# Start-up and tail of a two-layer interaction kernel: four banks for the weight transposes, later top-layer loads, earlier top products

### What does this kernel compute?

```python
e = jnp.stack([tbl_0[ids[:, 0]], ..., tbl_31[ids[:, 31]]], axis=1)   # (512, 32, 64)

def _cin_layer(h, x0, W, b):
    z = jnp.einsum('bhd,bmd->bhmd', h, x0).reshape(bsz, H * M, d)
    out = jnp.einsum('bcd,oc->bod', z, W) + b[None, :, None]
    return jax.nn.relu(out)

out0 = _cin_layer(e, e, W0, b0)              # W0 (128, 32*32)
next_hidden, direct0 = out0[:, :64, :], out0[:, 64:, :]
direct1 = _cin_layer(next_hidden, e, W1, b1) # W1 (128, 64*32)
z = jnp.sum(jnp.concatenate([direct0, direct1], axis=1), axis=-1)    # (512, 192)
h = jnp.concatenate([z, dense_ctx], axis=1)                          # (512, 208)
h = jnp.maximum(h @ W_top1 + b_top1, 0.0)    # W_top1 (208, 512)
h = jnp.maximum(h @ W_top2 + b_top2, 0.0)    # W_top2 (512, 256)
y = h @ W_top3                               # (512, 1)
```

### Which lines change?

Five things are changed. The transposes of W1 go into four PSUM banks, two groups of columns per bank, with one semaphore step for each bank, where before two banks took one group each in turns. ScalarE converts all eight groups before it copies x of tile 0. The dense input is transposed into a half of out0, and TensorE waits for the converted W1 only before layer 1's first products. The offsets are loaded from ScalarE's queue in place of SyncE's. The top-layer weights and biases are loaded in step 64, behind the last hid copies, where before it was step 1; the four products with zA run in the last step, ahead of the split products of the last tile, into other banks.

```diff
--- before.py
+++ after.py
@@ -113,9 +113,14 @@
         f0 = pb("f0", [P, N])
         f1 = pb("f1", [P, 2, N])
         zv4 = pb("zv4", [P, N])
-        mlp1 = [f1[:, 0, :], f1[:, 1, :], out1[:, 0, :], out1[:, 1, :]]
-        mlp2 = [f0[:, :], zv4[:, :]]
-        mlp3 = out0[0:1, 0, :]
+        wbanks = [out1[:, 0, :], out1[:, 1, :], f1[:, 0, :], f1[:, 1, :]]
+        mlp1 = [out0[:, 0, :], out0[:, 1, :], f0[:, :], zv4[:, :]]
+        mlp2 = [f1[:, 0, :], f1[:, 1, :]]
+        mlp3 = out1[0:1, 0, :]
+
+        def w_of(j):
+
+            return wbanks[j // 2][:, j % 2 * 2 * P:(j % 2 + 1) * 2 * P]
 
         idx_in = sem("idx_in")
         idx_ready = sem("idx_ready")
@@ -180,7 +185,6 @@
         @block.sync
         def _(sp):
             sp.dma_start(idx[:, :], ids).then_inc(idx_in, 16)
-            sp.dma_start(off[:, :], offsets).then_inc(idx_in, 16)
             sp.dma_start(w0, W0).then_inc(w_in, 16)
             sp.dma_start(ident[:, :], eye).then_inc(c_in, 16)
             sp.dma_start(w1, W1).then_inc(c_in, 16)
@@ -246,7 +250,7 @@
                     load1(i + (1 - LAG), model + 1 - LAG)
                 if 0 <= model - 1 < TILES:
                     copies(i - 1, model - 1)
-                if model == 1:
+                if model == TILES:
                     sp.wait_ge(zeroed, 2)
                     sp.dma_start(wtA[0:ND, :], Wt1[3 * H:3 * H + ND, :]).then_inc(m_in, 16)
                     sp.dma_start(wtA[H:P, :], Wt1[0:H, :]).then_inc(m_in, 16)
@@ -303,6 +307,7 @@
 
         @block.scalar
         def _(act):
+            act.dma_start(off[:, :], offsets).then_inc(idx_in, 16)
             act.dma_start(b0_sb[:, :], b0.rearrange("(o a) -> o a", a=1)).then_inc(b_in, 16)
             act.dma_start(b1_sb[:, :], b1.rearrange("(o a) -> o a", a=1)).then_inc(b_in, 16)
             act.dma_start(dense_sb[:, :, :], dense.rearrange("(g p) n -> p g n", p=P)).then_inc(b_in, 16)
@@ -317,12 +322,12 @@
             nc.scalar.activation(w0x[:, :, :], f1[:, 0, :].rearrange("p (c n) -> p c n", n=P), ACT.Copy).then_inc(w_hi_done, 1)
             act.wait_ge(transposed, 2)
             nc.scalar.activation(w04[:, :], f1[:, 1, 0:P], ACT.Copy).then_inc(w_hi_done, 1)
-            fixed0(0, 0)
             for j in range(C1):
-                act.wait_ge(transposed, 3 + j)
-                src = out1[:, j % 2, 0:2 * P].rearrange("p (c n) -> p c n", n=P)
+                act.wait_ge(transposed, 3 + j // 2)
+                src = w_of(j).rearrange("p (c n) -> p c n", n=P)
                 dst = w1x[:, j, :, :] if j < NE else w1_hi[:, j - NE, :, :]
                 nc.scalar.activation(dst, src, ACT.Copy).then_inc(w_hi_done, 1)
+            fixed0(0, 0)
             act.wait_ge(b_in, 16 * 3)
 
             def fixed1(t, model):
@@ -422,13 +427,13 @@
             last.then_inc(w0s_done, 1)
 
             for j in range(NE, C1):
-                dve.wait_ge(w_hi_done, 3 + j)
-                src = out1[:, j % 2, 0:2 * P].rearrange("p (c n) -> p c n", n=P)
+                dve.wait_ge(w_hi_done, 4 + j // 2 * 2)
+                src = w_of(j).rearrange("p (c n) -> p c n", n=P)
                 nc.vector.tensor_tensor(w1_lo[:, j - NE, :, :], src, w1_hi[:, j - NE, :, :].bitcast(F32),
                                         ALU.subtract).then_inc(w_lo_done, 1)
             dve.wait_ge(dense_t_done, 1)
             dve.wait_ge(zeroed, 2)
-            nc.vector.tensor_copy(zA[0:ND, :], out1[0:ND, 0, :]).then_inc(dense_done, 1)
+            nc.vector.tensor_copy(zA[0:ND, :], out0[0:ND, 1, :]).then_inc(dense_done, 1)
 
             def body(i, model):
                 if model < TILES:
@@ -478,23 +483,24 @@
             last.then_inc(transposed, 1)
             pe.wait_ge(w0s_done, 2)
             nc.tensor.transpose(f1[:, 1, 0:P], w04_flat, ident[:, :]).then_inc(transposed, 1)
-            for j in range(C1):
-                if j >= 2:
-                    pe.wait_ge(w_hi_done, 1 + j)
-                    if j - 2 >= NE:
-                        pe.wait_ge(w_lo_done, j - 1 - NE)
-                for half in range(2):
-                    last = nc.tensor.transpose(out1[:, j % 2, half * P:(half + 1) * P],
-                                               w1[:, half * R * F + j:(half + 1) * R * F:C1], ident[:, :])
+            for n in range(C1 // 2):
+                if n >= 2:
+                    pe.wait_ge(w_hi_done, n - 1)
+                for j in (2 * n, 2 * n + 1):
+                    for half in range(2):
+                        last = nc.tensor.transpose(w_of(j)[:, half * P:(half + 1) * P],
+                                                   w1[:, half * R * F + j:(half + 1) * R * F:C1], ident[:, :])
                 last.then_inc(transposed, 1)
-            pe.wait_ge(w_hi_done, 2 + C1)
-            pe.wait_ge(w_lo_done, NS)
             pe.wait_ge(b_in, 16 * 3)
             for g in range(BG):
-                last = nc.tensor.transpose(out1[0:ND, 0, g * P:(g + 1) * P], dense_sb[:, g, :], ident[:, :])
+                last = nc.tensor.transpose(out0[0:ND, 1, g * P:(g + 1) * P], dense_sb[:, g, :], ident[:, :])
             last.then_inc(dense_t_done, 1)
 
             def pairs0(i, model):
+                if model == 0:
+                    pe.wait_ge(w_hi_done, 2)
+                if model == 1:
+                    pe.wait_ge(dense_done, 1)
                 if model > 1:
                     pe.wait_ge(hid_done, i - 1)
                     pe.wait_ge(sum0_done, i - 1)
@@ -511,7 +517,8 @@
 
             def exact1(t, model):
                 if model == 0:
-                    pe.wait_ge(dense_done, 1)
+                    pe.wait_ge(w_hi_done, 2 + C1)
+                    pe.wait_ge(w_lo_done, NS)
                 if model > 1:
                     pe.wait_ge(sum1_done, t - 1)
                 for j in range(NE):
@@ -538,16 +545,18 @@
                     exact1(i - LAG, model - LAG)
                 if model < TILES:
                     rest0(i, model)
+                if model == STEPS - 1:
+                    pe.wait_ge(m_in, 16 * 7)
+                    pe.wait_ge(sum0_done, TILES)
+                    for k in range(K1):
+                        nc.tensor.matmul(mlp1[k], wtA[:, k * P:(k + 1) * P], zA[:, :], start=True, stop=False)
                 if model >= LAG:
                     split1(i - LAG, model - LAG)
 
             steps(pe, body)
 
-            pe.wait_ge(m_in, 16 * 7)
-            pe.wait_ge(sum0_done, TILES)
             pe.wait_ge(sum1_done, TILES)
             for k in range(K1):
-                nc.tensor.matmul(mlp1[k], wtA[:, k * P:(k + 1) * P], zA[:, :], start=True, stop=False)
                 nc.tensor.matmul(mlp1[k], wtB[:, k * P:(k + 1) * P], zB[:, :], start=False, stop=True).then_inc(m1_done, 1)
             for j in range(K2):
                 for k in range(K1):
```

### What does the profiler show before the change?

The page is one execution under the profiler, slowest core; times in us unless marked ns, Lnnn a source line. Parts: engine busy times, 40 slices in busy tenths (PEclk is TensorE's granted clock), DMA queues, the critical chain, the costliest instruction groups (busy, mean ns, idle before and its releaser), DMA issues.

```text
span 1076.2 us, 15854 instructions
## 1 busy us (share of the span) xinstructions
PE 1042.7 (97%) x3325; PEld 628.3 (58%) x3325; DVE 836.5 (78%) x813; ACT 806.7 (75%) x2642; POOL 886.5 (82%) x514
## 2 busy tenths in 40 slices
PE   3789999999999999999999999999999999999997
PEld 1355665566566566556656656655665665665563
DVE  3687877787788888878878877887887887788660
ACT  2468777877887787788778778778877877877772
POOL 4199889888988988898898898889889889887871
PEclk9999999999999999999999999999999999999999
DMA  6998888888888888888888888888888888888510
GB/s 195 345 371 293 282 256 287 299 258 271 306 259 267 292 281 264 281 300 253 276 304 265 263 290 284 266 276 302 259 267 304 262 267 290 286 258 275 183 20 0
DMA packets 89425, 283.92 MB, mean 264 GB/s; under 512 B 12401, under 2 KB 29553, under 8 KB 64706
## 3 DMA queue, kind: packets, MB, share of 16 engines
q1 hardware_dynamic: 84498, 279.52, 78.4%
q0 software_dynamic: 4096, 4.20, 1.4%
q10 hardware_dynamic: 816, 0.03, 0.0%
HBM read 241.77 MB, written 8.39 MB: 232 GB/s over the span
## 4 chain that ended last, share of the span: by engine, by line
PE 92%; POOL 2%; ACT 2%; DMA 2%; SPq 1%; DVE 1%; issue 1%; POOLq 0%; DVEq 0%; ACTq 0%
PE out L530 39%; PE out L520 29%; PE out L504 20%; POOL z_lo L290 2%; PE out L510 1%; DMA x<-x_dram 1%; ACT z_hi L357 1%; ACT junk L349 0%; SPq L257 0%; PE f L555 0%; PE zv L555 0%; DMA off<-in_offsets 0%; DMA emb<-in_tables,idx 0%; POOL emb L272 0%; PE out L487 0%
## 5 line engine op out<-in xcount | busy, mean ns | idle before, releaser
L290 POOL TENSOR_TENSOR z_lo<-z,z_hi 128x1024 fp32r<-128x1024 f32 x320 | 753.9, 2385 | 129.7 <-ACT z_hi L357 128.7
L357 ACT ACTIVATE z_hi<-z 128x1024 fp32r<-128x1024 f32 x320 | 326.7, 1069 | 80.9 <-DVE z L465 76.8
L465 DVE TENSOR_TENSOR z<-s,f 128x1024 f32<-128x1024 f32 x320 | 372.9, 1215 | 1.9
L520 PE MATMUL out<-z1x,w1x 128*128 128x512 f32 x768 | 341.8, 595 | 4.1 <-DVE z1x L465 4.1
L465 DVE TENSOR_TENSOR z1x<-s,f 128x1024 f32<-128x1024 f32 x192 | 225.4, 1218 | 114.8 <-ACT f L332 102.3
L530 PE MATMUL out<-z_hi,w_hi 128*128 128x512 f32 x640 | 255.3, 399 | 4.4 <-POOL z_lo L290 4.3
L520 PEld LDWEIGHTS out<-z1x,w1x 128*128 128x128 f32 x768 | 146.4, 191 | 188.5 <-issue 187.1
L530 PE MATMUL out<-z_lo,w_hi 128*128 128x512 f32 x640 | 253.7, 396 | 0.0
L530 PE MATMUL out<-z_hi,w_lo 128*128 128x512 f32 x640 | 253.5, 396 | 0.0
L504 PE MATMUL out<-z,w0x 128*128 128x512 f32 x512 | 232.6, 597 | 4.3 <-DVE z L441 2.8
L441 DVE TENSOR_TENSOR z<-s,f 128x1024 f32<-128x1024 f32 x128 | 154.9, 1219 | 72.4 <-PE out L504 68.9
(11 more groups left out here) (57 smaller groups left out, 300.9 us busy)
## 6 DMA issues: line engine op xcount, KB each, us to landing
s<-x_dram SPq DMA_DIRECT2D x192, 1024.0 KB, 8.6
hid<-hid SPq DMA_DIRECT2D x128, 256.0 KB
x<-x_dram SPq DMA_DIRECT2D x64, 256.0 KB, 4.0
s<-x_dram SPq DMA_DIRECT2D x64, 256.0 KB, 7.2
x_dram<-emb SPq DMA_DIRECT2D x64, 128.0 KB
emb<-in_tables,idx_now POOLq DMA_INDIRECT x120, 6.3
z<-in_L_rec_W SPq DMA_DIRECT2D x1, 1024.0 KB, 6.7
z<-in_L_rec_W SPq DMA_DIRECT2D x1, 512.0 KB, 5.0
```

Of the source, the lines that this page charges most:

```text
L290: nc.gpsimd.tensor_tensor(z1_lo[:, k, :, :], z1[:, k, :, :], z1_hi[:, k, :, :].bitcast(F32), ALU.subtract).then_inc(lo1_done, 1)
L357: nc.scalar.activation(z1_hi[:, k, :, :], z1[:, k, :, :], ACT.Copy).then_inc(hi1_done, 1)
L465: nc.vector.tensor_tensor(dst, s1[:, mt % 2, j, :].unsqueeze(1).broadcast_to([P, 2, N]), f1[:, :, :], ALU.mult).then_inc(mult1_done, 1)
L520: last = nc.tensor.matmul(out1[:, model % 2, :], w1x[:, j, h, :], z1x[:, j, h, :], start=(j == 0 and h == 0), stop=False)
```

### How long did it take before?

| | before |
|---|---|
| median of 3 runs | 1079.69 us (1077.93 to 1081.83) |
| the profiled execution's own time | 1078.01 us |
| its span | 1076.2 us |
| granted TensorE clock, mean over the span | 0.997 |
| PE busy | 1042.7 us (97%) |
| POOL busy | 886.5 us (82%) |
| DVE busy | 836.5 us (78%) |
| ACT busy | 806.7 us (75%) |
| DMA, mean | 264 GB/s |
| share of TensorE (PE) in the chain that ended last | 92% |

### Did it help?

The kernel needs nearly the same time, 0.27% less.

| | before | after |
|---|---|---|
| median | 1078.89 us (16 runs, 1077.50 to 1081.83) | 1075.80 us (16 runs, 1074.91 to 1077.28) |
| ratio | | 0.9973, 95% interval 0.9965 to 0.9981 |
| the profiled execution's own time | 1078.01 us | 1075.02 us |
| its span | 1076.2 us | 1073.2 us |
| PE busy | 1042.7 us | 1042.0 us |

The changed kernel is 2.9 us faster by the ratio (2.1 to 3.8 us), where 7 us were forecast. TensorE's work is the same (1042.7 and 1042.0 us), so most of the 3.0 us between the two spans is idle time that went away at the two ends.

The account below looks back on a forecast made before the run. TensorE is never short of work in steady state, so only start-up and tail can change: 3.5 + 3.5 = 7 us, from 1079.7 to 1072.7 us, expected between 1067.5 and 1077 us.

Parts of the forecast that it names:

- the tail's wait: Tail: four zA products, 3.7 us, move before the last split products, where TensorE waits for GpSimd's z_lo; 3.5 us gained.
- the weights' term: Start-up, wait for hid copies: 0.95 MB of top-layer weights no longer share the DMA engines, about 2.4 us gained.
- The prediction's other step in the tail: Tail: top-layer weights, issued after the last hid copies at 1024, land by about 1036, before TensorE needs them near 1041.
- the next limit: Start-up: with the copy to zA about 5 us sooner, the embeddings' first load limits next.
- The rival of the prediction: Start-up: 3.25 MB of next loads delay hid some 4 us, giving about 1080 us; within 0.3% had chance 0.13.
- the prediction's smaller term: Start-up, wait for the hid copies: earlier issue shortens it by about 1 us.

### Why was the prediction right in direction, and wrong in the tail's wait and the weights' term?

The forecast was 7 us of gain, 3.5 from the start-up and 3.5 from the tail. Measured were 2.9 us (ratio 0.9973, interval 0.9965 to 0.9981), by the two profiles 1.1 us from the tail and 1.9 us from the start-up. The direction was right, both halves were too large, and the time lay inside the stated range of 1067.5 to 1077 us, near its slow end. A ratio of 0.9973 is a change of less than 0.3%, to which the prediction had given a chance of 0.13.

**The main cause of the smaller gain: in the tail TensorE was hardly waiting where the products were put.** The prediction said that the four products with zA (layer 0's sums; 3.43 us of work) would hide in TensorE's wait for GpSimd's low parts of the last tile, since the first of the five is ready only near 1044.4 us and TensorE would come to this place near 1041. That step failed: it left out the last tile's exact products, which TensorE runs first. The chain of waits before named GpSimd there, and a chain names the one engine that ended last, not the idle time of the others. By TensorE's own timeline it worked on the last tile's exact products until 1047.3 us, when two of the five low parts were done, and it caught up with GpSimd only for the last part. It had 8.2 us for the 7.0 us of split products, a slack of 1.2 us, so 1.2 of the 3.43 us were hidden and some 2.2 us were only moved. From TensorE's last layer-0 products to the end the tail went from 61.8 to 60.7 us, a gain of 1.1. With the products alone put back behind the last sums it was 61.9 us again. With the products put where TensorE did stand idle, in the 2.5 us of ScalarE's last sums, it was 58.9 us, and that kernel took 1073.3 us. The prediction's other step in the tail was right: the late top-layer weights were there when TensorE came to the products at 1045.6 us.

**In the start-up the mechanism was right up to the copies of hid, and the term for the top-layer weights was wrong.** That the transposes and conversions of layer 1's weights end earlier was right and even larger than said (the copy to zA moved by 7.7 us, not by 5), and so was the next limit, the first load of tile 0: VectorE's products from it start 3.0 us earlier. Also right was that the copies of hid (layer 0's lower half) keep most of that from the end, since f1, ScalarE's copy of them that layer 1 begins with, moved by only 1.9 us, and TensorE's first uninterrupted work follows f1 by 21.1 us in both profiles (42.41 to 63.51, 40.48 to 61.61). Wrong was what sets their landing. The prediction took 2.4 of its 3.5 us of start-up gain from the 0.95 MB of top-layer weights that leave this stretch. With those loads put back into step 1, f1 came at 41.21 us, amid the 40.48 to 42.24 of four kernels without them; and with the start-up of before and the weights moved to the late place, f1 stayed at 42.48 us against 42.41. The weights are issued behind the hid copies, and what is issued behind does not delay them: with the next 3.5 MB of loads (the prediction had counted 3.25) held back as well until hid had landed, f1 was no earlier (42.24 us). The bytes ahead do: in a kernel that leaves out 1.5 MB of layer 1's first tile, so that this tile's values are not right, f1 came at 36.01 us and the time fell by another 4.4 us.

Those bytes are queued from the moment when tile 1's loads can be issued, and the change does not set that moment: 21.74 and 21.39 us in the two kernels with the old start-up, 20.80 in the changed kernel's profile, 21.47 to 21.95 in five further kernels with the new one. What the change adds is that the loads of tile 2 and of layer 1 follow sooner, as VectorE is done with tile 0 sooner: tile 2's came 4.6 and 4.9 us behind tile 1's with the old start-up and 2.6 to 2.9 us behind them with the new one.

Luck has a part in the 1.9 us: 0.9 of them are tile 1's loads, which began early in this one profile. Over the three profiles with the new start-up and its loads unaltered, TensorE's last layer-0 products begin at 1012.47, 1013.16 and 1013.83 us, with the old start-up at 1014.37 and 1014.49, which is 1.3 us on average. By time it is 1.9 us, twice, but with wide intervals: 0.8 to 3.2 us for the kernel with only the products put back, against before; and about 0 to 4 us between the kernel before with late loads and well-placed zA products (1075.3 us, ratio 0.9958) and the same with the new start-up (1073.3 us, 0.9940). So the start-up gave 1 to 2 us, and the prediction's smaller term, about 1 us from earlier issue, is what is left of its 3.5. That this comes from the sooner loads alone is argued from the order of issue; no run changed only that.

The Trainium skill, "DMA: Bandwidth & Descriptors", section "Queues, rings and completion order", states that on each DMA engine the descriptors of an issuing engine's queue are consumed in ring order, though completion is not first-in, first-out for an issuing engine's DMAs. The traces here agree with the order: holding back 3.5 MB of later loads didn't make hid land earlier than 42.2 us, and 1.5 MB less ahead of it did (36.0 us). It doesn't account for the last stretch before 42.2 us, which ran at 12 to 95 GB/s with few engines still at work.

**The rival of the prediction did not come about.** It was that the loads of the following tiles, now issued while hid is under way, delay it by some 4 us and eat the gain. They are issued early (from 32.6 us), and they do no harm that can be seen: with them held back the kernel took 1076.3 us, against 1075.8.

### What carries over to other kernels?

Work that is moved ahead saves only what it fills of the idle time of its own engine, so read that engine's timeline at the new place, with its waits, and not the chain's entry, which names whoever ended last: here the chain showed GpSimd for nearly 12 us, and TensorE had 1.2 us to spare, while 2.5 us stood open a few instructions further on. In the full queue of this start-up a transfer waited for the bytes issued ahead of it (1.5 MB less brought it 4.5 to 6.2 us forward) and not for those behind (3.5 MB less brought nothing), so look at what precedes it first. Follow an earlier start from wait to wait until one of them does not move (here 7.7, 3.0, 2.5, 1.9 us, and of the last 0.9 by luck), before counting it.

### What did the runs show of the hardware?

**The clock after the last sums.** TensorE stands idle for 2.6 us while ScalarE sums the last tile. With the zA products ahead of the split products it had been busy without a gap before that; in one of four profiles with this tail, the changed kernel's, the zB products then ran at the full clock of 2.4 GHz (3.7 us), and in the other three partly or almost wholly at the lower level of 1.2 GHz: 5.2, 5.4 and 6.8 us. In the kernel before and in the one with the products put back, TensorE waited 0.7 us for the last low part and then 2.65 us for the sums, and the clock stayed full. So the same idle time is followed by a drop in some executions and not in others, and what decides it stays open. For the 5.4 us, the windows of the kernel with the held loads (PE busy, clock, DMA share, GB/s):
```profile
1060.00:1062.00 2.00, 1.11 (x3) 1.00 0.00 0
1062.00:1064.00 2.00, 2.00 (x4) 0.52 0.00 0
```
The tails of the four (60.7, 62.3, 62.4 and 63.8 us) differ by no more than this. In both profiles in which the zA products fill the idle time the clock stayed full, and the zB products took 3.4 us. The Trainium skill, "TensorE: Matmul & The Clock Gate", section "What's actually happening", says that the array's clock is gated by how busy it has been of late; the three drops behind this idle time agree with that.

Whether this is also why filling the gap brought more by time than its trace shows stays open. Against the kernel that differs only in the place of these products, with them behind the sums, it brought 4.5 us by the ratios (0.9940, 0.9982) and 2.9 us by the two tails; the intervals allow 2.7 to 6.4 us, so the 1.6 us left over may be noise. A drop costs about that on average in the four profiles (0, 1.5, 1.7 and 3.1 us), but the profiles of the two kernels with the products behind the sums show none. The mean granted clock of the timed executions, which is all that is on record of them, gives the idea little support: of 25 executions of the kernel before, the 9 at a clock of 0.997 took 1079.2 us on average and the 12 at 0.995 took 1079.1; only the 3 at 0.994 were slower, with 1081.1.

**How much a start-up varies.** With the same start-up up to the issue of the hid copies, f1 came between 40.48 and 42.24 us in five kernels. Most of this is there when tile 1's loads begin (20.80 to 21.95 us): from then to f1 it took 19.4 to 19.9 us in four of them and 20.7 in the one that holds loads back, and 20.7 and 21.1 us in the two with the old start-up. TensorE's last layer-0 products began 0.5 to 1.9 us earlier than before in four of them (1012.47 to 1013.83 against 1014.37), and 0.4 us later in the one that holds loads back. A single pair of profiles is no measure of a start-up gain of 1 to 2 us; the timed rounds are.
